# Graph network and expert layer on one core: preparation dealt anew among the engines, and one more wait in the expert loop

**Profiler page.** The page is one execution under the profiler, slowest core; times in us unless marked ns, Lnnn a source line. Parts: engine busy times, 40 slices in busy tenths (PEclk is TensorE's granted clock), DMA queues, the critical chain, the costliest instruction groups (busy, mean ns, idle before and its releaser), DMA issues.

```text
span 1903.6 us, 30090 instructions
## 1 busy us (share of the span) xinstructions
PE 1787.1 (94%) x10902; PEld 1099.1 (58%) x10903; DVE 1054.7 (55%) x2190; ACT 622.2 (33%) x1287; POOL 357.5 (19%) x443
## 2 busy tenths in 40 slices
PE   4799999999999999999999999999999999839996
PEld 2575555565445754456544566445664556539996
DVE  7888888753445534355334553344543566627775
ACT  2554445432122322123321223112241121216663
POOL 1111222203556200000000000000000031325555
PEclk9799999999999999999999999999999999959998
DMA  8950000003443100000000000000000011754543
GB/s 260 336 188 1 2 2 1 2 1 133 138 138 127 66 1 1 1 1 1 2 1 1 1 1 2 1 0 1 1 1 1 23 54 37 299 188 76 84 76 54
DMA packets 74241, 109.57 MB, mean 58 GB/s; under 512 B 12077, under 2 KB 65112, under 8 KB 72818
## 3 DMA queue, kind: packets, MB, share of 16 engines
q1 hardware_dynamic: 49724, 49.17, 8.3%
q0 software_dynamic: 18368, 38.09, 8.0%
q10 hardware_dynamic: 6006, 20.40, 2.8%
HBM read 43.59 MB, written 65.05 MB: 57 GB/s over the span
## 4 chain that ended last, share of the span: by engine, by line
PE 72%; issue 14%; POOL 7%; DVE 4%; ACT 1%; DMA 1%; POOLq 1%; ACTq 0%; DVEq 0%
PE bank L1682 37%; PE bank L1706 26%; PE bank L1657 5%; PE bank L1732 3%; POOL out L649 3%; POOL slot_in L626 2%; POOL tick L648 1%; DMA out<-slot_y,dest 1%; ACT stage L1378 0%; DVE st L707 0%; DVE hot_key L901 0%; POOL rstd L618 0%; PE bank L1769 0%; DVE hot_row L897 0%; DMA e_dst<-in_dst 0%
## 5 line engine op out<-in xcount | busy, mean ns | idle before, releaser
L1682 PE MATMUL bank<-adj,r_hi 128*128 128x512 fp8e4 (+4 forms) x2100 | 729.4, 352 | 0.0
L1682 PE MATMUL bank<-adj,r_lo 128*128 128x512 fp8e4 (+4 forms) x2016 | 701.5, 352 | 0.0
L1682 PEld LDWEIGHTS bank<-adj,r_hi 128*128 128x128 f16 x2100 | 205.4, 98 | 181.5
L1682 PEld LDWEIGHTS bank<-adj,r_lo 128*128 128x128 f16 x2016 | 197.2, 98 | 172.7
L787 DVE SCALAR_TENSOR_TENSOR m_lo<-bank,msg_unit,m_hi 128x512 f16<-128x512 f32 (+4 forms) x84 | 57.2, 681 | 284.3 <-ACT m_hi L1308 283.9
L1706 PE MATMUL bank<-x_hi,wht_hi 128*128 128x512 f16 (+4 forms) x504 | 177.8, 353 | 0.7 <-DVE m_lo L787 0.7
L1706 PE MATMUL bank<-x_hi,wht_lo 128*128 128x512 f16 (+4 forms) x504 | 177.8, 353 | 0.0
L1706 PE MATMUL bank<-x_lo,wht_hi 128*128 128x512 f16 (+4 forms) x504 | 177.8, 353 | 0.0
L1706 PE MATMUL bank<-m_hi,wct_hi 128*128 128x512 f16 (+4 forms) x504 | 177.7, 353 | 0.0
L1706 PE MATMUL bank<-m_hi,wct_lo 128*128 128x512 f16 (+4 forms) x504 | 177.6, 352 | 0.0
L1706 PE MATMUL bank<-m_lo,wct_hi 128*128 128x512 f16 (+4 forms) x504 | 177.6, 352 | 0.0
(11 more groups left out here) (310 smaller groups left out, 2884.6 us busy)
## 6 DMA issues: line engine op xcount, KB each, us to landing
slot_in<-fill_rows SPq DMA_DIRECT2D x2, 13520.0 KB, 65.4
ffn_scratch<-pair POOLq DMA_DIRECT2D x32, 512.0 KB, 3.3
ffn_w<-ffn_scratch ACTq DMA_DIRECT2D x8, 2048.0 KB, 18.7
x_rows<-in_L_ffn_W POOLq DMA_DIRECT2D x32, 256.0 KB, 3.9
slot_x<-slot_in SPq DMA_DIRECT2D x30, 260.0 KB, 3.2
xa<-in_x ACTq DMA_DIRECT2D x2, 1536.0 KB, 12.3
x<-in_x SPq DMA_DIRECT2D x1, 3072.0 KB
out<-x SPq DMA_DIRECT2D x4, 512.0 KB
```

The lines of the kernel that those rows point to most:

```text
L1682: last = mm(bank[f][:, 0:n], r[:, q, f * P:(f + 1) * P], c, start=q == 0 and i == 0, stop=q == NT - 1 and i == len(todo) - 1)
```

**Starting point.**

| What | Value |
|---|---|
| median of 3 runs | 1904.7 us (1903.87 to 1906.11) |
| profiled execution | 1905.45 us, span 1903.6 us |
| PE (TensorE matmul) busy | 1787.1 us, 94% |
| DVE (VectorE) busy | 1054.7 us, 55% |
| ACT (ScalarE) busy | 622.2 us, 33% |
| POOL (GpSimd) busy | 357.5 us, 19% |
| chain that ended last | PE 72%, issue 14%, POOL 7%, DVE 4%, ACT 1%, DMA 1% |
| L649, adding to the output, x58 | 91.0 us, 1570 ns each |

**Task.**

```python
x = x + gnn(layernorm(x))          # 6 steps
#   h   = relu(f @ W1.T + b1) @ W2.T + b2
#   msg = segment_sum(h[src], dst)
#   f   = GRU(msg, f)              # W_ih, b_ih, W_hh, b_hh
x = x + ffn(layernorm(x))          # gate, top 2 of 8, softmax
#   y_e = relu(x @ W1[e] + b1[e]) @ W2[e] + b2[e]
#   out = sum over the two chosen experts of weight * y_e
```

**Patch.** The second part of x's statistics leaves VectorE: ScalarE takes sums and squared deviations of tiles 12 to 24, GpSimd makes the reciprocal root and normalises these tiles. ScalarE also takes the 16-bit copies of the edge keys, the copies of `slot_row` and b1, and W_hh's scaling, for which TensorE waits in two parts. Degree keys are made turn by turn. The check of the counts is dealt over five places of the first full turn. In the expert loop GpSimd waits for `y_out1` ahead of half 0, and the weight loads of experts 3 to 7 share one semaphore.

```diff
 # GpSimd, preparation
+            pool.wait_ge(sem("x_moments"), 2 + NT - X_FIRST)
+            pool.tensor_scalar(rstd[:, X_FIRST:NT], x_squares[:, X_FIRST:NT], XS ** -2 / D, 1e-5 * XS ** -2, ALU.mult, ALU.add).then_inc(sem("var_ready"), 1)
...
+            for t in range(X_FIRST, NT):
+                pool.tensor_scalar(xa[:, t, :], xa[:, t, :], x_mean[:, t:t + 1], rstd[:, t:t + 1], ALU.add, ALU.mult).then_inc(sem("x_norm"), 1)
 # GpSimd, expert loop
                         pool.wait_ge(sem(f"y_ready{j}"), n + 2)
+                        if j == 0:
+                            pool.wait_ge(sem("y_out1"), pool.snap(n * 16 + 16))
                         pool.tensor_tensor(tick[:, j:j + 1], valid[:], valid[:], ALU.mult).then_inc(sem("ticks"), 1)
 # VectorE
-            v.tensor_copy(e_lo[:], e_dst[:])
-            v.tensor_copy(e_row[:], e_src[:]).then_inc(sem("keys"), 1)
...
-            link(v.tensor_copy(deg_keyi, slot_key[:].rearrange("p n s -> p (n s)")))
...
+                    link(v.tensor_copy(deg_keyi[:], slot_key[:, HALVES * i * GROUP:HALVES * (i + 1) * GROUP, :].rearrange("p n s -> p (n s)")))
...
-                if w == 1 and b == 0:
-                    sorted_check()
+                if w == 0 and b in CHECK_AT:            # (12, 15, 19, 21, 23)
+                    sorted_check(CHECK_AT.index(b))     # one of its five operations
...
-            dve.wait_ge(sem("x_rest"), 32)
-            x_stats(1)
...
-            for c in range(3):
-                v.tensor_tensor(whn[:, 2 * c:2 * c + 2, :], whn[:, 2 * c:2 * c + 2, :],
...
 # ScalarE
+            for t in range(X_FIRST, NT):
+                last = a.activation(xa[:, t, :], xa[:, t, :], ACT.Copy, accum_out=x_sum[:, t:t + 1])
...
+            def spread(t):
+                act.wait_ge(sem("x_moments"), 2)
+                a.activation(unread[t - X_FIRST], xa[:, t, :], ACT.Square, bias=x_mean[:, t:t + 1], accum_out=x_squares[:, t:t + 1]).then_inc(sem("x_moments"), 1)
...
             for u in range(X_EARLY):
...
-                normalise(4 + 2 * u)
-                normalise(5 + 2 * u)
+                if u < 4:
+                    normalise(4 + 2 * u)
+                    normalise(5 + 2 * u)
                 state_part(u)
...
+                for t in range(SPREAD_AT[u], SPREAD_AT[u + 1]):   # (12, 12, 14, 16, 18, 21, 25)
+                    spread(t)
...
+            act.wait_ge(sem("peaks"), 4)
+            for o in range(GT):
+                a.activation(whn[:, o, :], whn[:, o, :], ACT.Copy, scale=gate_mul[:, 1, o:o + 1]).then_inc(sem("wh_scaled"), 1)
 # ScalarE, expert weights
-                act.dma_start(ffn_w[e][:].bitcast(F32), ffn_dram[e]).then_inc(sem(f"ffn_in{e}"), 16)
+                act.dma_start(ffn_w[e][:].bitcast(F32), ffn_dram[e]).then_inc(sem(f"ffn_in{min(e, 3)}"), 16)
```

More of the change, by code:

```diff
@@ L64 @@
 AHEAD = 14
+SPREAD_AT = (12, 12, 14, 16, 18, 21, 25)
+CHECK_AT = (12, 15, 19, 21, 23)
 RELU_AT = (14, 16, 17, 19, 20, 22, 23, 25, 26)
@@ L240, in gnn_ffn @@
         turn_row = bb("turn_row", [P, TURN_SLOTS, 2], F16)
-        deg_key = bb("deg_key", [P, NSL * SLOTS, 2], F16)
+        deg_key = bb("deg_key", [P, TURN_SLOTS, 2], F16)
+        deg_keyi = bb("deg_keyi", [P, TURN_SLOTS], I32)
         turn_key = bb("turn_key", [P, TURN_SLOTS, 2], F16)
@@ L248, in gnn_ffn @@
         hot_key = bb("hot_key", [P, DEEP, US, KCOLS], F16)
-        deg_keyi = hot_key[:, DEEP - 2:DEEP].rearrange("p d s k -> p (d s k)").bitcast(I32)[:, 0:NSL * SLOTS]
         hot_row = [bb(f"hot_row{s}", [P, 2, US, P], F16) for s in range(2)]
@@ L269, in gnn_ffn @@
         expo = bb("expo", [P, NT], F32)
+        x_sum = bb("x_sum", [P, NT], F32)
+        x_mean = bb("x_mean", [P, NT], F32)
+        x_squares = bb("x_squares", [P, NT], F32)
         ones_f = bb("ones_f", [P, P], F32)
@@ L272, in gnn_ffn @@
         bs.close()
+        unread = [t[:].rearrange(names).bitcast(F32)[:, k * D:(k + 1) * D] for t, names, n in ((picked, "p g n -> p (g n)", 10), (above, "p i g n -> p (i g n)", 10))
+                  for k in range(n)]
         x_end = [m[:, NW % 2].rearrange("p t n -> p (t n)").bitcast(F32) for m in (m_hi, m_lo)]
@@ L552, in _ @@
             pool.wait_ge(sem("p0"), 2)
-            for i, (t0, t1) in enumerate(X_PARTS):
-                pool.wait_ge(sem("var_ready"), i + 1)
-                pool.tensor_tensor(rstd[:, t0:t1], rstd[:, t0:t1], expo[:, t0:t1], ALU.pow).then_inc(sem("rstd_ready"), 1)
+            pool.wait_ge(sem("var_ready"), 1)
+            pool.tensor_tensor(rstd[:, 0:X_FIRST], rstd[:, 0:X_FIRST], expo[:, 0:X_FIRST], ALU.pow).then_inc(sem("rstd_ready"), 1)
+            pool.wait_ge(sem("x_moments"), 2 + NT - X_FIRST)
+            pool.tensor_scalar(rstd[:, X_FIRST:NT], x_squares[:, X_FIRST:NT], XS ** -2 / D, 1e-5 * XS ** -2, ALU.mult, ALU.add).then_inc(sem("var_ready"), 1)
+            pool.wait_ge(sem("var_ready"), 2)
+            pool.tensor_tensor(rstd[:, X_FIRST:NT], rstd[:, X_FIRST:NT], expo[:, X_FIRST:NT], ALU.pow).then_inc(sem("rstd_ready"), 1)
+            pool.wait_ge(sem("rstd_ready"), 2)
+            pool.wait_ge(sem("x_norm"), X_FIRST)
+            for t in range(X_FIRST, NT):
+                pool.tensor_scalar(xa[:, t, :], xa[:, t, :], x_mean[:, t:t + 1], rstd[:, t:t + 1], ALU.add, ALU.mult).then_inc(sem("x_norm"), 1)
             for p in range(NU // 2):
@@ L686, in _ @@
             link(v.scalar_tensor_tensor(e_dst[:], e_dst[:], SW - 1, e_tmp[:], ALU.bitwise_and, ALU.bitwise_or))
-            v.tensor_copy(e_lo[:], e_dst[:])
-            link(v.tensor_scalar(e_src[:], e_src[:], P - 1, None, ALU.bitwise_and))
-            v.tensor_copy(e_row[:], e_src[:]).then_inc(sem("keys"), 1)
+            v.tensor_scalar(e_src[:], e_src[:], P - 1, None, ALU.bitwise_and).then_inc(sem("keys"), 1)
             dve.wait_ge(sem("first_b"), 1)
@@ L702, in _, with x_stats @@
             last.then_inc(sem("above"), 1)
-            def x_stats(i):
-                t0, t1 = X_PARTS[i]
+            def x_stats():
+                t0, t1 = 0, X_FIRST
                 for t in range(t0, t1):
@@ L712, in x_stats, with x_shift @@
                 v.tensor_scalar(rstd[:, t0:t1], mv[:, t0:t1, 1], 1e-5, XS ** -2, ALU.add, ALU.mult).then_inc(sem("var_ready"), 1)
-            def x_shift(i):
-                t0, t1 = X_PARTS[i]
-                dve.wait_ge(sem("rstd_ready"), i + 1)
+            def x_shift():
+                t0, t1 = 0, X_FIRST
+                dve.wait_ge(sem("rstd_ready"), 1)
                 v.scalar_tensor_tensor(shift[:, t0:t1], mv[:, t0:t1, 0], -1.0, rstd[:, t0:t1], ALU.mult, ALU.mult).then_inc(sem("shift_ready"), 1)
             dve.wait_ge(sem("x_first"), 16)
-            x_stats(0)
+            x_stats()
             dve.wait_ge(inputs, INPUTS)
@@ L734, in _ @@
                 link(v.tensor_scalar(small[:, 6 + t:7 + t], b1_col[:, t:t + 1], sc[:, 2 + t:3 + t], XS, ALU.mult, ALU.mult))
+            link(v.memset(b1_rows[:], 0.0))
             for t in range(DT):
@@ L738, in _ @@
             last.then_inc(sem("w1_scaled"), 1)
-            x_shift(0)
+            x_shift()
             v.memset(msg_unit[:], 2.0 ** -DEG_BITS)
-            link(v.memset(b1_rows[:], 0.0))
             v.tensor_tensor(gate_bias[:, 0:4], bih_col[:, 0:4], bhh_col[:, 0:4], ALU.add)
@@ L748, in _ @@
                 v.tensor_tensor(slot_key[:, h * half_n:(h + 1) * half_n, :], bank[2 + h][:, 0:half_n * SLOTS].rearrange("p (n s) -> p n s", s=SLOTS),
[L749 to L752, removed]
-            link(v.tensor_copy(deg_keyi, slot_key[:].rearrange("p n s -> p (n s)")))
-            link(v.tensor_scalar(deg_keyi, deg_keyi, ~(KEY - SW), None, ALU.bitwise_and))
-            v.tensor_scalar(deg_key[:], deg_keyi.rearrange("p (n a) -> p n a", a=1).broadcast_to([P, NSL * SLOTS, 2]), float(KEY), -1.0, ALU.min, ALU.max).then_inc(sem("slot_tables"), 1)
+                                slice_off[:, h * half_n:(h + 1) * half_n].rearrange("p (n a) -> p n a", a=1).broadcast_to([P, half_n, SLOTS]), ALU.subtract)\
+                 .then_inc(sem("slot_tables"), 1)
+            dve.wait_ge(sem("slot_tables"), 4)
             def state_part(u):
@@ L865, in step_end, with sorted_check @@
                 state_lo(s, NW - 1)
-            def sorted_check():
+            def sorted_check(k):
                 counts, places = counted[:, 0], counted[:, 1]
[L869 to L875, removed]
+                if k == 0:
+                    dve.wait_ge(sem("counted"), 4)
+                    dve.wait_ge(sem("more_clear"), 1)
+                    link(v.scalar_tensor_tensor(gap[:], counts.rearrange("a i n -> a (i n)"), -1.0, counts.rearrange("a i n -> a (i n)"), ALU.add, ALU.mult))
+                elif k == 1:
+                    link(v.scalar_tensor_tensor(gap[:], places.rearrange("a i n -> a (i n)"), 2.0, gap[:], ALU.mult, ALU.subtract))
+                elif k == 2:
+                    link(v.tensor_reduce(more[0:1, 0:1], gap[:], AX.X, ALU.max))
+                elif k == 3:
```

(77 more changed lines are left out.)

**Forecast.** VectorE was taken to set the pace for the first 150 us, then TensorE, with GpSimd's loop limiting the tiles. Preparation's gain of about 9 us, less some 0.7 us, cancels the tiles' 9 us loss: 1905 us, 1898 to 1912.

**After the run.** The kernel needs nearly the same time, 0.2% more.

The changed kernel takes 1907.88 us (median of 12 runs, 1906.63 to 1912.01), the kernel before 1904.58 us (12 runs, 1902.5 to 1906.99). The ratio is 1.002, 95% interval 1.0013 to 1.0028: slower by 0.2%.

What follows compares the result with a forecast made beforehand.

Steps and rivals of the forecast that it cites:

- The preparation's gain: Ahead of the tiles: work moved off VectorE and the dealt check gain about 9 us, less some 0.7 us for degree keys.
- The two sides: Whole kernel: preparation's gain, about 9 us less some 0.7 us, and the expert tiles' loss, about 9 us, cancel; same 0.41.
- The loop becomes GpSimd's: Expert tiles: waiting for half 1's landing makes GpSimd's loop the limit, about 6.5 us a tile against 6.19 us, costing about 9 us.
- the four terms foreseen: GpSimd's expert loop: 3.8 us landing, about 0.1 us to react, 0.7 us tick to send, 1.94 us half 0 to half 1.
- The check: Overflow check, 147.71 to 151.78 us: 4.07 us on the chain while TensorE waits; dealt over a turn it should cost nothing.
- The statistics, the step that failed: VectorE, 10 to 50 us: second statistics, 4.27 us plus about 1 us aggregation, leave with other work, about 12 us, counted as 5 us.
- The slower course that was named: ScalarE's new work keeps preparation's gain to the check's 4 us while tiles lose 9 us: 1910 us; chance of slower 0.32.
- The shared semaphore of the weights: Expert weight loads: merging their semaphore costs nothing, as all loads end before the tiles need them.

**Why the prediction was right on the total, and where a step missed.**

The main cause of the outcome is the wait in the expert loop: GpSimd holds half 0 of a tile until half 1 of the tile before has landed. Added alone to the kernel before it cost 11.7 us (1916.54 against 1904.81 us). With a wait of the same form that was met already in its place, the changed kernel took 1896.19 us, again 11.7 us less. The preparation's gain of 8.6 us (1904.81 to 1896.19 us) does not cover that, and the kernel is 3.3 us slower.

- **The total.** The forecast was no change, 1905 us, from 1898 to 1912 us; 1907.88 us were measured. The two sides were foreseen at 8.3 us of gain and 9 us of loss, and were 8.6 and 11.7 us. The mechanism of the loss was right and its size too small. That the gain came out near 8.3 us is partly luck: one of the moves it was added up from cost time, and others gained more than was said for them. Its sum also counts 5 us as half of 12 us, which is 6 us. And VectorE does not set the pace through all of the first 150 us, as was said: in the kernel before, the chain lies mostly on TensorE from 89 to 131 us.
- **The loop becomes GpSimd's.** It was said that half 1 lands 0.35 us after the point at which GpSimd used to go on, and that this landing would set a period of 6.5 us in place of 6.19 us. The mean is 6.56 us (183.8 us over 28 distances). At 1761 us, for one, it is 6.83 us: 3.94 us from half 1 to the tick of the next half 0, 0.73 us to its sending, 2.16 us to half 1. The first term was foreseen at 3.9 us and the second at 0.7 us; the last was sized too low, at the 1.94 us of one tile before. Some tiles come sooner, so that the mean stayed near 6.5 us. By the profiles' 10.6 us the loss was 1.6 us over the forecast, by the timed runs' 11.7 us it was 2.7 us over. Rounding took part of it: the four terms foreseen add up to 6.54 us, which over 28 distances gives 9.8 us and not 9 us.
- **The fixed part of a landing.** The landing is 3.9 us (median) for 128 rows of 1 KB. The Trainium skill, page "DMA: Bandwidth & Descriptors", section "Anatomy of one DMA — SWDGE (gpsimd) path", says that a DMA sent by GpSimd has a fixed cost of about 2 us, most of it the wait for the receipt and not for the bytes. The landings in the trace are longer than that fixed cost, at least 2.7 us and up to 4.9 us after the changed kernel's sendings; no run here parts receipt from bytes.
- **The check.** It was said that 4.07 us of VectorE work on the chain would vanish once dealt over a turn. With the check in one piece the changed kernel took 1911.77 us, so the dealing is worth 3.9 us by the medians; the runs of the two kernels overlap, so this is rough. That it lies near 4.07 us is partly luck, as the trace shows two effects. With the check in one piece the first gate sums start 4.5 us later than in the changed kernel (152.67 against 148.17 us), and the twelve matmuls then take 4.01 us in place of 2.27 us, so that they end 6.2 us later. It was the same in the kernel before: TensorE waited 2.70 us for VectorE at the check and did only short groups from 148 to 154 us; then the granted clock over 150 to 160 us was 0.66, a mix of the two levels of 1.2 and 2.4 GHz, with gate matmuls every 0.37 us. It is 1.00 there now, 2.4 GHz. Against that the changed kernel has a stretch at 0.79 of its own, from 128 to 136 us (1.00 in the kernel before), and has it with the check in one piece as well.
- **The statistics, the step that failed.** The prediction took the second statistics (4.27 us on VectorE's chain, and 1 us of aggregation) as the largest part of what leaves the chain, and counted about half of the sum because ScalarE gets work in return. With the statistics put back on VectorE, tiles 12 to 24 normalised on ScalarE again and all other moves kept, the kernel took 1904.77 us, 3.1 us less than the changed one. So this move costs, and the others (table copies, degree keys, W_hh's scaling) gain more than the 4.3 us that were said for all: 8.6 us less 3.9 us for the check plus 3.1 us are 7.8 us, if the parts add up. The traces show 5.3 us of it at the first sums of relu (90.26 us in the kernel before, 85.00 us with the statistics put back). The slower course that was named, that ScalarE's new work leaves only the check's 4 us of gain and the time is 1910 us, so holds for the statistics and not for the other moves.
- **Where the statistics' move gained and lost.** In the changed kernel the chain runs through ScalarE, which waits for x until 28.33 us, sums for 5.3 us, and only then copies `slot_row`, at 33.8 us, where it did so at 31.2 us with the statistics put back. Its squares then stand between the tiles that TensorE waits for. By 54.9 us the two kernels stand at the same matmuls at the same time (54.93 and 54.88 us): what VectorE was spared, ScalarE used up. The loss comes later. The changed kernel is still 0.3 us ahead at 63.1 us, where VectorE looks for the largest weights, and 1.3 us behind at W_hh's first transposes (68.67 against 67.36 us). It is 2.6 us behind at the first gate sums; on the way its granted clock is 0.68 against 0.85 from 84 to 92 us and 0.79 against 1.00 from 128 to 136 us. It is 2.0 us behind when the first half 1 is sent (1713.55 against 1711.51 us).
- **GpSimd's normalising.** The prediction gave it no price. While GpSimd normalised from 60.3 to 68.8 us, three of VectorE's operations on 128x6 elements, one after the other on the chain, took 0.50 us each in place of 0.17 us, and two instructions ahead of them took 0.6 us longer together. From 63.1 us to W_hh's transposes that makes 5.5 us, where it was 3.9 us with the statistics put back. The Trainium skill, page "SBUF — State Buffer", section "Who interferes with whom", says that GpSimd shares one pair of ports with VectorE, and that of two instructions that both want it the later waits for the other's whole instruction. The trace fits this for the three: 8.50 us over 13 tiles are 0.65 us an instruction, and the 0.33 us more on each of VectorE's operations are less than one of them. But two more operations on 128x6 elements right behind, at 67.12 and 67.20 us, took 0.16 and 0.17 us. That the ports are the cause is not shown: no run here gave that work to another engine while the statistics stayed moved, so how much of the 3.1 us it is was not isolated.
- **The shared semaphore of the weights.** It was said to cost nothing, and no cost shows. With it, but with a wait that was met already, the tiles took 171.8 us from the first half 1 to the last; in the kernel before, with separate semaphores, they took 173.2 us.

**What to carry to other kernels.**

A wait that only orders two transfers can turn a loop with slack into a loop of one landing plus two sendings: before adding one, lay the landing (here 3.9 us) beside the time at which the next sending was ready anyhow, and multiply the difference by the trips. Such a wait may have its reason: the Trainium skill, page "DMA: Bandwidth & Descriptors", section "Rules for kernel authors", says that of two accumulating transfers on the same bytes one can be lost; no run here shows that. Work taken off the busiest engine is a gain only if the engine that gets it isn't next in line, and if it doesn't slow the others there: here ScalarE was next, so 5.3 us less work for VectorE had won 0.3 us by 63 us; then VectorE's chain ran slower beside GpSimd's part of the work, and in the end the kernel was 3.1 us slower.

**What the runs showed that was not expected.**

- Three operations of VectorE on 128x6 elements went from 0.17 to 0.50 us while GpSimd ran tensor instructions of 0.65 us; two right behind them did not.
- A pause of TensorE was paid twice: with the check in one piece, twelve gate matmuls after it took 4.01 us, and 2.27 us without the pause.
- Landings of the same 128 KB additions took from 2.7 to 4.9 us in one run, and the tiles of the changed kernel stand from 5.40 us (1845.49 to 1850.89 us) to 7.15 us (1801.35 to 1808.50 us) apart. What sets the length was not followed up.
